# Second-layer weight loads of a mixture-of-experts kernel: all on the GpSimd DMA queue, with a ring of ten slots

### What does this kernel compute?

```python
# x: 4 x 4096 x 1024, float32
xn = layernorm(x)
# first branch: phasor attention, 16 heads of 64
k = exp(1j * 10 * (xn @ Wk)); v = xn @ Wv
pos   = real(cumsum(v * rotors) * conj(rotors)) / sqrt(t + 1)
assoc = real(cumsum(v * conj(shift(k))) * k) / sqrt(t + 1)
attn = (pos * gate0 + assoc * gate1) @ Wo
# second branch: 8 experts, top 1, computed for every token
p = softmax(xn @ gate_w); idx = argmax(p)
for e in range(8):
    h = gelu(xn @ w1[e] + b1[e])        # 1024 -> 4096
    y = h @ w2[e] + b2[e]               # 4096 -> 1024
    ffn += where(idx == e, p[idx], 0)[:, None] * y
return x + attn + ffn
```

### Which lines change?

The w2 pieces of odd number, which SyncE issued, are now issued by GpSimd like the even ones, so that all sixteen pieces of a chunk are on the GpSimd queue in their order. The ring of w2 has ten slots in place of eight, and each slot has one semaphore.

```diff
-    W2SLOTS = min(8, max(1, NKCG * NH))
+    W2SLOTS = min(10, max(1, NKCG * NH))
+    if NKCG * NH > 8:
+        W2SLOTS = 10
...
-               "yp0", "yp1", "yp2", "yp3", "yp4", "yp5", "yp6", "yp7",
-               "gcw0", "gcw1", "gcw2", "gcw3",
+               "gp8", "gp9", "gcw0", "gcw1", "gcw2", "gcw3",
...
-                    if up % 2 == 0:
-                        @block.gpsimd
-                        def _(g, e=e, up=up, slot=slot, dst=dst, src=src):
-                            if up >= W2SLOTS:
-                                wg.need(g, tok_t_w2free[up - W2SLOTS])
-                            wg.need(g, tok_cast_w2[e])
-                            tok_g_w2p[up] = D["gp%d" % slot].inc(
-                                g.dma_start(dst, src))
-                    else:
-                        @block.sync
-                        def _(y, e=e, up=up, slot=slot, dst=dst, src=src):
-                            if up >= W2SLOTS:
-                                wy.need(y, tok_t_w2free[up - W2SLOTS])
-                            wy.need(y, tok_cast_w2[e])
-                            tok_g_w2p[up] = D["yp%d" % slot].inc(
-                                y.dma_start(dst, src))
+
+                    @block.gpsimd
+                    def _(g, e=e, up=up, slot=slot, dst=dst, src=src):
+                        if up >= W2SLOTS:
+                            wg.need(g, tok_t_w2free[up - W2SLOTS])
+                        wg.need(g, tok_cast_w2[e])
+                        tok_g_w2p[up] = D["gp%d" % slot].inc(
+                            g.dma_start(dst, src))
```

### Where does the old version spend its time?

One profiled execution on the slowest core, in us unless ns is written; L12 is line 12 of the kernel. 1 busy time (PEld: TensorE's weight loads), 2 busy tenths in 40 slices (PEclk: granted clock), 3 DMA queues, 4 the chain that ended last, 5 costly groups with the idle time before them and its releaser, 6 DMA issues.

```text
span 6457.7 us, 52333 instructions; the slowest of 8 cores (6372.9 to 6457.7 us)
## 1 busy us (share of the span) xinstructions
PE 4192.7 (65%) x18224; PEld 1858.8 (29%) x18224; DVE 1429.2 (22%) x2651; ACT 1749.4 (27%) x2240; POOL 298.3 (5%) x471
## 2 busy tenths in 40 slices
PE   1022678777885777477873778577793777667773
PEld 0022233333332333232331333233341333223331
DVE  2133112112212211111112231123201322013221
ACT  1011233333323233133232332133322323123330
POOL 1000000000000000000000000000000000000000
PEclk9999989898997888788986989788896889878896
DMA  5865644343443444643546435543446444443333
GB/s 86 110 108 89 155 124 144 117 140 118 133 144 109 133 138 130 109 128 115 143 127 129 135 120 163 97 142 124 137 140 140 120 122 145 94 140 111 115 116 128
DMA packets 371633, 810.04 MB, mean 125 GB/s; under 512 B 71080, under 2 KB 246440, under 8 KB 337584
## 3 DMA queue, kind: packets, MB, share of 16 engines
q1 hardware_dynamic: 181616, 531.92, 24.6%
q0 software_dynamic: 189760, 274.77, 22.7%
HBM read 930.36 MB, written 157.29 MB: 168 GB/s over the span
## 4 chain that ended last, share of the span: by engine, by line
PE 53%; ACT 16%; DMA 15%; DVE 9%; issue 5%; SPq 1%; DVEq 0%; ACTq 0%; POOL 0%; POOLq 0%
PE f_y L992 24%; PE f_h L931 22%; ACT L116 7%; DMA w1ring<-w1c 6%; DMA w2c<-w 5%; ACT f_h L116 3%; DMA ln_x<-xfh 2%; PE a_kv L634 2%; PE a_kv L639 2%; DVE accf L116 1%; ACT a_bnt L116 1%; DVE ln_stg L116 1%; ACT a_bnp L116 1%; DMA o_x<-xown 1%; PE ln_tr L415 1%
## 5 line engine op out<-in xcount | busy, mean ns | idle before, releaser
L931 PE MATMUL f_h<-f_xn,w1ring 128*128 128x512 bf16 x8192 | 1986.7, 403 | 1484.2 <-DMA w1ring<-w1c 762.7
L992 PE MATMUL f_y<-f_w,f_h 128*128 128x512 bf16 x8192 | 1784.2, 380 | 51.9 <-DVE accf L116 51.9
L931 PEld LDWEIGHTS f_h<-f_xn,w1ring 128*128 128x128 bf16 x8192 | 819.5, 102 | 2642.1 <-issue 1840.2
L116 ACT ACT_TABLE_LOAD x432 | 554.3, 1283 | 3720.0 <-PE f_h L931 2124.8
L992 PEld LDWEIGHTS f_y<-f_w,f_h 128*128 128x128 bf16 x8192 | 801.3, 98 | 1028.3 <-issue 70.7
L116 ACT ACTIVATE f_h<-f_h,b_s 128x512 bf16<-128x512 f32 x1024 | 704.9, 688 | 753.0 <-PE f_h L931 727.5
L116 DVE TENSOR_SCALAR a_tA<-a_bnp 128x512 f32<-128x512 f32 x64 | 27.3, 427 | 2299.4 <-ACT a_bnt L116 2299.4
L116 DVE SCALAR_TENSOR_TENSOR accf<-f_y,se_tm,accf 128x512 bf16<-128x512 f32 x224 | 168.1, 750 | 1268.5 <-PE f_y L992 1247.9
L116 DVE TENSOR_TENSOR_SCAN a_cb<-a_p,carries,consts 128x512 f32<-128x512 f32 x256 | 328.5, 1283 | 27.6 <-DVE a_p L116 1.4
L415 PE MATMUL ln_tr<-ident_s,ln_xn 128*128 128x128 f32 x256 | 62.1, 424 | 392.0 <-DVE ln_xn L116 392.0
L853 POOL DMA_DIRECT2D f_w<-w2c x256 | 137.0, 549 | 2028.0 <-PE f_y L992 1923.3
(11 more groups left out here) (69 smaller groups left out, 1441.3 us busy)
## 6 DMA issues: line engine op xcount, KB each, us to landing
w1ring<-w1c SPq DMA_DIRECT2D x256, 1024.0 KB, 5.5
f_w<-w2c SPq DMA_DIRECT2D x256, 512.0 KB, 4.0
f_w<-w2c POOLq DMA_DIRECT2D x256, 512.0 KB, 4.1
w1c<-w POOLq DMA_DIRECT2D x64, 1024.0 KB, 13.9
w2c<-w POOLq DMA_DIRECT2D x128, 512.0 KB, 13.6
f_xn<-xnscr SPq DMA_DIRECT2D x32, 1024.0 KB, 7.9
a_wk<-wkc SPq DMA_DIRECT2D x64, 256.0 KB, 5.3
a_wv<-wvc SPq DMA_DIRECT2D x64, 256.0 KB, 6.1
```

What stands on the lines that cost most here:

```text
L116: ins = fn(*a, **k)
L931: ins = t.matmul(hps[ctg % NHPS][:, 0:FCH], w1ring[:, slot * KT * W1CO + kt * W1CO + ct * P: slot * KT * W1CO + kt * W1CO + (ct + 1) * P], ...
L992: ins = t.matmul(yps[tt][:, 0:MMW], hsb[:, kc * FCH + tt * P: kc * FCH + (tt + 1) * P], w2ring[:, slot * KCG * MMW + k2 * MMW: slot * KCG ...
```

### How fast was the old version?

| | before |
|---|---|
| median of the timed runs | 6472.36 us (6466.37 to 6478.35) |
| the profiled execution | 6459.26 us |
| its span, slowest core | 6457.7 us |
| busy: PE, ACT, DVE, POOL | 65%, 27%, 22%, 5% of the span |
| mean traffic of DMA | 125 GB/s |
| chain that ended last, by line | PE L992 24%, PE L931 22%, ACT L116 7%, DMA w1ring<-w1c 6%, DMA w2c<-w 5% |

### What happened to the run time?

The kernel now needs 10.8% less time.

| | before | after |
|---|---|---|
| runs without a disturbed die | 6466.37 to 6480.63 us | 5768.84 to 5777.33 us |
| ratio, with its 95% interval | 1 | 0.8918 (0.8904 to 0.8932) |
| span of the profiled execution | 6457.7 us | 5756.5 us |
| mean granted clock of TensorE, that core | 0.877 | 0.922 |

The kernel became 10.8% faster. In many executions one die or both show a lower clock and a longer time, in those of the changed kernel above all (its median over all runs is 6020.18 us); every ratio here leaves such runs out, and for one experiment the cores of one undisturbed die are compared.

What follows compares the result with a forecast made beforehand. TensorE was taken to bound the second layer, with the time at stake in its idle at chunk boundaries. The terms 285 + 40 + 42 + 45 - 70 = 342 us off 6472 us gave 6130 us, range 6040 to 6270 us.

Steps and rivals of the forecast that it cites:

- the mechanism inside an expert: At chunk boundaries SyncE's last odd w2 piece waits for a second-layer slot, holding tokens and w1; TensorE idles 13.39 us.
- The mechanism at an expert change: At an expert's beginning casts come first and a w1 load of 16.45 us follows, 84 us together; this stays.
- What stays is the cast at an expert's beginning.: At expert changes, the chain's casts from 4129.47 to 4197.38 us and the w1 load behind them remain, 84 us together.
- 420 us of waits at five expert changes: Part of the 762.7 us of TensorE's waits for w1, put down to five cast stalls at expert changes.
- A sixth, early change: Early expert change, counted with the first load as some 60 us of w1 waits outside the 285 us that go.
- 40 us for all expert changes: At five expert changes the w1 load no longer queues behind w2 pieces and tokens: 8 us less each.
- 285 us of waits for w1 at boundaries inside an expert: Waits for w1 left beside expert changes and first load, nearly all at chunk boundaries; all 285 us go.
- waits for attention loads held in SyncE's queue, 42 us: Attention loads held in the same SyncE queue as the odd w2 pieces give back 42 us.
- first matmuls after a stall at full clock, 45 us: Without the idle, first matmuls run at full clock: 16 took 4.92 us against 3.6 us warm; 45 us in all.
- ScalarE work that the wait for w1 had hidden, 70 us back: At about every fourth boundary, an attention step's ScalarE work now delays the first gelus, 8 times 9 us: 70 us lost.
- The way to the other side: One queue delivers second-half w2 pieces late beside casts; 32 second halves wait 15 us, 480 us, 6610 us; slower by over 2%: 0.03.

### Why was the prediction wrong?

The time fell by about 700 us; 342 us were forecast, with 6040 us as the lower end of the range, and it became about 5770 us. The direction and the mechanism inside an expert were right. The mechanism at an expert change was wrong, and with it the size, about half of what was measured.

**The main cause of the gain.** SyncE issues its DMAs in order. Ahead of each chunk's tokens and w1 it had four w2 pieces. At every boundary these waited for slots that the running second layer was still reading, and at an expert change for casts of w2 that only began when that layer was done. SyncE could issue the w1 load only behind them, though its data and slot had been ready, and TensorE sat idle for it. Waits for w1 fell from 762.7 to 108.8 us. With only the place of these pieces in SyncE's order changed, two queues and eight slots kept, the kernel already took 0.8987 of the time before, against 0.8918 for the full change.

**The step that failed: "What stays is the cast at an expert's beginning."** The chain showed casts of w2 and behind them a w1 load, 84 us together. The prediction took this for a dependence of w1 on the casts and let 420 us of waits at five expert changes stay, less 40 us. Behind these five changes, in the first 30 us of a new expert, the waits were 431.0 us before and 9.7 us after. A sixth, early change, whose wait was forecast to stay too, had 35.4 us and then none. But the casts in the chain are those of w2, while the first layer needs w1 alone, and the casts of w1 were earlier in the order and done: at one change of the changed kernel SyncE issued w1 of the new expert at 3102.24 us, and the casts of w2 began at 3162.5 us. The link between the two was a queue: w1 load behind w2 piece, w2 piece behind its cast. When only the 32 pieces of that place were moved to GpSimd, the longest wait for w1 fell from 86.8 to 30.3 us and the kernel took 0.9356 of the time, about 417 us less, where the prediction had 40 us for all expert changes. When only they were put back into the changed kernel, waits of up to 83.9 us came back and it took 0.9484 of the time before. The SyncE queue's own waits had the answer before: 478.1 us behind casts of w2, in a queue that issues no cast and had only pieces of w2 to load from them.

**The 285 us of waits for w1 at boundaries inside an expert,** forecast to go, were about right. With only the pieces of the expert changes moved to GpSimd, 371.3 us of waits for w1 remained, and with all moved and ten slots 108.8 us, so 262.5 us went. What is left in the changed kernel is mainly the first load (34.9 us) and waits in the middle of a first layer, where the ring of w1 has two slots. The latter grew, which the prediction did not have: away from the boundaries TensorE waited 42.9 us for w1 before and 86.7 us after.

**The waits for attention loads held in SyncE's queue, 42 us,** were right: they are gone in the changed kernel.

**The first matmuls after a stall at full clock, 45 us,** were about right: some 48 us of the difference in span are left when the waits are taken off. That is a remainder; the mean matmul of the first layer, 403 ns before and 398 ns after, bears out some 40 us of it. The rows show how it comes. In the stall of 86.48 us the granted clock was 0.53 and then 0.50, the 1.2 GHz level, and the 16 matmuls after it took 5.63 us; where the second layer runs straight into the first, 16 took 3.62 us. The Trainium skill, TensorE: Matmul & The Clock Gate, "What's actually happening", says that the clock passes either half or all of its pulses by how busy TensorE has been; these levels agree.

**The ScalarE work that the wait for w1 had hidden, 70 us back,** was of the right kind. In the first 30 us behind the 31 boundaries the waits for the gelu rose from 89.0 to 175.1 us, by 86 us, with a wait of about 14 us at ten of them in place of three. Further inside the layers they fell by 43 us, so in all they rose from 721.0 to 763.8 us, by 43 us. Why they fell there stays open.

**The way to the other side,** that one queue would bring w2 too late, did not come about: the second layer waited 3.8 us in all for w2 on one queue, and with eight slots 6.6 us on another core. The gain is not one of faster transfers either: w1 loads even slowed from 5.5 to 6.4 us when nothing but w2's queue and ring had changed, and two queues in the right order did not beat one (0.8987 against 0.8918). The Trainium skill, DMA: Bandwidth & Descriptors, "Issuing engines are not separate DMA queues", says that starting DMAs from several engines saves only the sequencer's time to start them; the pair of ratios agrees. What the choice of engine was worth here lay in which loads stood behind which waits.

In short, by waits: 654 us of waits for w1 (forecast 325), 42 us of waits for attention loads (42), a remainder of 48 us put down to the clock (45), less 43 us of waits for the gelu (70), make the 701 us by which the span fell.

### What carries over to other kernels?

When the chain goes from one transfer to another, ask whether the second needs the first's data or only stands behind it in an issuing queue; look at that queue's own waits, and at which tensor each load needs. In an in-order queue, put the loads that can go early ahead of those that must wait for a slot or a cast, or give the latter another queue. Here the order was worth 10% and two more slots beside it next to nothing, though in the bad order the same two slots, added alone, were worth 3.4%.

### What did the runs show that was not expected?

Casts with a full DMA share cost little once no w1 load stood behind them: at one expert change the stretch of casts grew from 67.2 to 89.9 us, its traffic from 117 to 181 GB/s, and the matmuls in it from none to 55.29 us. The slack isn't large. At another change, on the same core, the last cast landed at 2653.71 us and the second layer began at 2659.27 us. The w2 pieces could be issued only in between (L854), one of them took 29.59 us to land, and TensorE waited 3.07 us for it. The chain of the changed kernel goes through casts there:

```profile
2625.14 28.57 DMA w2c<-w
2654.28 2.99 POOL f_w L854 x6
2658.52 1.45 POOL w1c L291 x2
2659.97 29.59 DMA f_w<-w2c
2690.12 7.03 PE f_y L985 x24
```

The 3.8 us that the second layer waits for w2 in all show that it was a near tie and not a stall; a faster first layer would turn it into one. That is argued from the rows; no run tried it.
